# One block of twelve scaled on GpSimd instead of VectorE, and shorter arithmetic for the quantisation scales, in the expert stage of a transformer step

## The chip, the cores and the metric

The kernel runs on one core of a Trainium2 chip. A core has TensorE (matmuls, PE in the profile, with its weight loads as PEld), VectorE (DVE), ScalarE (ACT), GpSimd (POOL) and SyncE (SP, which here only issues DMAs). The engines run their own instruction queues in order and meet at semaphores. The metric is the device time in microseconds (us), as the median of several executions.

## The reference

The input is 512 tokens of 512 numbers. Four blocks follow, each with a residual: a self-attention, a strided cross-attention and an MLP with layer norms; a causal attention; and a last block that takes most of the time. That last block quantises its weights on the fly, runs an attention with 8 query heads and 2 key-value heads, and then a mixture of 8 experts of which each token uses 2:

```python
def qgroup(w):                         # groups of 128 along the row
    w2 = w.reshape(-1, 128)
    wmax, wmin = max(w2, -1), min(w2, -1)
    scales = clip(wmax - wmin, 1e-05, None) / 15
    base = clip(round(-wmin / scales), 0, 15)
    return (clip(round(w2 / scales) + base, 0, 15) - base) * scales
...
for e in range(8):
    up = silu(hn @ qgroup(w1[e]).T) * (hn @ qgroup(w3[e]).T)
    moe = moe + rw[:, e:e + 1] * (up @ qgroup(w2[e]).T)
```

Each expert has 1792 hidden units, so w1, w3 (1792 x 512) and w2 (512 x 1792) of 8 experts go through `qgroup`: 8 x 3 x 1792 x 512 weights in float32.

## The kernel before

The change lies in the last phase, `phase_experts`. The weights come as 112 tiles (`E * FT` = 8 experts x 14 slices of 128 hidden units). A tile is 128 partitions x 12 blocks x 128 numbers: 4 blocks of w1, 4 of w3, 4 of w2. Each block on each partition is one quantisation group. Eight tile buffers (`TILES = 8`) lie in a ring; four of them are part of the tensor `wT`, the other four are named `moe_tile`, so one line of code appears under both names in the profile. SP reloads a buffer as soon as TensorE has transposed what was in it.

The tokens, sorted by expert, fill 15 slots of 128 rows. Slots are worked in pairs: 8 pairs for each of the 14 slices, 112 pairs in all, and every eighth pair has one slot only. Every engine walks the same sequence of ticks; in the steady state one tick handles one tile and one pair. All orders are written out by hand. In tick t VectorE does, in order (`first_half`, `second_half`):

1. add the output of an earlier pair from PSUM (L1588, or the copy L1585 in the first slice);
2. on even ticks part 0 of the scale arithmetic for two tiles at once (128x24 numbers, L1536);
3. the maximum of each group of tile t+6 (L1153, 1536 numbers); on even ticks part 1 (L1540);
4. `round_unit` of tile t+2: min with 15, plus 2^23, over 11 blocks, in one operation (L857, 1408 numbers); it waits for ScalarE's scaling of that tile; on even ticks part 2, a reciprocal (L1542);
5. `own_scale` of tile t+3: VectorE's own block, the twelfth (`OWN = 1`), is multiplied by the inverse scale, and the shift is subtracted (L1558, 128 numbers); on even ticks part 3 (L1544);
6. the minimum of each group of tile t+6 (L1153), split in two at block 6 with the `gate` product of the current pair between (L1577). `GATE_AT` has the block at which the gate comes; for the one-slot pair it is 0, so there the gate comes ahead of an unsplit minimum;
7. on even ticks part 4 (L1546); `own_clip` of tile t+3 (L1566), a max and min over the own block, which waits for `own_scaled`; on even ticks parts 5 (L1548) and 6 (L1550). Part 6 raises `scales_ready`.

Each part from 1 on waits for the part before it through the semaphore `scale_step`.

The other engines around this: ScalarE scales the first 11 blocks of tile t+3 (`scale_groups`, L851, 11 instructions; it waits for `scales_ready`), copies the transposed weights out of PSUM (L1687, L1694), and does the SiLU (L1700) and the copy of the transposed product (L1706). GpSimd takes the tiles in order: `dequantise(u)` waits until tile u is rounded and clipped (semaphore `rounded`, at 2u+2), then does 12 instructions `(w + shift) * scale` (L863, one for each block), which raise `dequantised` after block 8 and after block 12. In tiles 16 to 23 it also issues one indirect DMA each (L1793). TensorE, in tick t, transposes 8 blocks of tile t (psT, L1819), transposes the product of the last pair (psU, L1840), does the hidden matmuls of the current pair (psH, L1832), transposes the last 4 blocks (psV, L1819), and does the output matmuls of the last pair (psY, L1851).

The order on GpSimd before the change, for the tiles from the third on:

```python
for u in range(2, N):
    dequantise(u)
    n = u - NUMBER_FROM
    if 0 <= n < 2 * TT:
        pool.indirect_dma_start(g["row_of"], ...)
```

Of the kernel before, what the change touches and what calls it, by code (L numbers as in the profile page):

```python
# [17 lines left out]
ALU = mybir.AluOpType  # L18
# [21 lines left out]
BLK = 12  # L40
# [7 lines left out]
ROUND = 1.5 * 2.0 ** 23  # L48
ROUND_UP = 2.0 ** 23
W13 = 2 * KC * P  # L50
TWICE = range(2, 5)
TILES = 8
# [773 lines left out]
HI, LO, SCALE, INV, BASE, SHIFT = range(6)  # L826
# [307 lines left out]
class Ring:  # L1134
# [12 lines left out]
    def scales_in(self, u):  # L1147
        return self.scales[u // 2 % 4][:, :, u % 2 * BLK:(u % 2 + 1) * BLK]
# [180 lines left out]


HIDDEN_AT, OUTPUT_AT = 5, 6
GATE_AT = (6, 6, 6, 6, 6, 6, 6, 0)
ROWS_AT, SHARES_AT = 5, 2
NUMBER_FROM, ROWS_KNOWN_AT = 2 * TILES, 5 * TILES
OWN = 1
SCALE_PARTS = 7
STATS, SCALE_LAG, ROUND_LAG = 6, 3, 2


def pair_at(first, tick):  # L1340

    return tick - first if 0 <= tick - first < PAIRS * FT else None
# [7 lines left out]
def phase_experts(nc, g, dram, out):  # L1350
# [5 lines left out]
    with ExitStack() as ctx:  # L1356
# [3 lines left out]
        tile, scales, scales_in = ring.tile, ring.scales, ring.scales_in  # L1360
# [62 lines left out]
        def live(u):  # L1423
            return 0 <= u < N
# [41 lines left out]
        def _(dve):  # L1466
# [63 lines left out]
            def scales_part(pair, part):  # L1530

                s = scales[pair % 4]
                hi, lo, scale, inv, base, shift = (s[:, i, :] for i in (HI, LO, SCALE, INV, BASE, SHIFT))
                if part == 0:
                    dve.wait_ge(extremes_done, 2 * pair + 2)
                    dve.tensor_tensor(scale, hi, lo, ALU.subtract).then_inc(scale_step, 1)  # L1536
                    return
                dve.wait_ge(scale_step, (SCALE_PARTS - 1) * pair + part)
                if part == 1:
                    dve.tensor_scalar(scale, scale, 1e-5, 1.0 / 15.0, ALU.max, ALU.mult).then_inc(scale_step, 1)  # L1540
                elif part == 2:
                    dve.reciprocal(inv, scale).then_inc(scale_step, 1)  # L1542
                elif part == 3:
                    dve.scalar_tensor_tensor(base, lo, -1.0, inv, ALU.mult, ALU.mult).then_inc(scale_step, 1)  # L1544
                elif part == 4:
                    dve.tensor_scalar(base, base, ROUND, ROUND, ALU.add, ALU.subtract).then_inc(scale_step, 1)  # L1546
                elif part == 5:
                    dve.tensor_scalar(base, base, 0.0, 15.0, ALU.max, ALU.min).then_inc(scale_step, 1)  # L1548
                else:
                    dve.tensor_scalar(shift, base, ROUND_UP, -1.0, ALU.add, ALU.mult).then_inc(scales_ready, 1)  # L1550

            def own_scale(u):

                if u % 2 == 0:
                    dve.wait_ge(scales_ready, u // 2 + 1)
                s = scales_in(u)
                for b in range(BLK - OWN, BLK):
                    ins = dve.tensor_scalar(tile[u % TILES][:, b, :], tile[u % TILES][:, b, :], s[:, INV, b:b + 1], s[:, SHIFT, b:b + 1],  # L1558
                                            ALU.mult, ALU.subtract)
                ins.then_inc(own_scaled, 1)  # L1560

            def own_clip(u):

                dve.wait_ge(own_scaled, u + 1)
                w = tile[u % TILES][:, BLK - OWN:, :]
                dve.tensor_scalar(w, w, ROUND_UP, ROUND_UP + 15.0, ALU.max, ALU.min).then_inc(rounded, 1)  # L1566
# [6 lines left out]
            def gate(pair):  # L1573
                n = len(slots_of(pair))
                dve.wait_ge(silu_done, pair + 1)
                wait(dve, up_turned, pair - 1)
                dve.tensor_tensor(up[pair % 2][:, 0:n, :], silu[pair % 2][:, 0:n, :], psH[pair % 2][:, 0:n, 1, :], ALU.mult)\  # L1577
                   .then_inc(gate_done, 1)
# [17 lines left out]
            def extreme(u, which, op, some=slice(0, BLK)):  # L1596
                if live(u) and u >= EARLY:
                    ring.extreme(dve, u, which, op, some)

            def part_of_scales(tick, part):  # L1600
                ahead = tick + STATS - 1
                if live(ahead) and ahead % 2 == 1:
                    scales_part(ahead // 2, part)
# [12 lines left out]
            def second_half(tick):  # L1616
                if live(tick + SCALE_LAG):
                    own_scale(tick + SCALE_LAG)
                part_of_scales(tick, 3)
                pair = pair_at(HIDDEN_AT, tick)  # L1620
                if pair is None:
                    extreme(tick + STATS, LO, ALU.min)
                else:
                    at = GATE_AT[pair % PAIRS]
                    if at > 0:
                        extreme(tick + STATS, LO, ALU.min, slice(0, at))
                    gate(pair)
                    if at < BLK:
                        extreme(tick + STATS, LO, ALU.min, slice(at, BLK))
                part_of_scales(tick, 4)  # L1630
                if live(tick + SCALE_LAG):
                    own_clip(tick + SCALE_LAG)
                part_of_scales(tick, 5)
                part_of_scales(tick, 6)

            def both(tick):
                first_half(tick)
# [25 lines left out]
            for t in range(TT):  # L1663
                dve.wait_ge(gathered[t], 16 * 2)
                for k in range(2):
                    ins = dve.scalar_tensor_tensor(g["x"][:, t, :], picked[:, k, t, :], g["rw"][:, k, t:t + 1], g["x"][:, t, :],
                                                   ALU.mult, ALU.add)
# [83 lines left out]
        @block.gpsimd  # L1751
        def _(pool):

            def residual(t):
                pool.wait_ge(normed, t + 1)
                pool.sem_inc(begun, 1)
                pool.tensor_tensor(g["x"][:, t, :], g["x"][:, t, :], g["a"][:, t, :], ALU.add).then_inc(x_ready, 1)

            def dequantise(u):
                pool.wait_ge(rounded, 2 * u + 2)  # L1760
                pool.sem_inc(begun, 1)
                for blocks in (range(0, 8), range(8, BLK)):
                    dequantise_groups(pool, tile[u % TILES], scales_in(u), blocks).then_inc(dequantised, 1)

            pool.iota(own_row[:, :, :], [[T, 2], [P, TT]], base=0, channel_multiplier=1).then_inc(numbered, 1)
            pool.iota(row_of[:, :], [[P, SLOTS]], base=2 * T, channel_multiplier=1).then_inc(numbered, 1)
            pool.memset(earlier, 1.0).then_inc(ones, 1)
            pool.memset(before, 1.0).then_inc(ones, 1)
            pool.memset(ones_all, 1.0).then_inc(ones, 1)
            pool.wait_ge(ones, 3)  # L1770
            pool.affine_select(out=before, in_=before, compare_op=ALU.is_gt, fill=0.0,
                               base=0, pattern=[[1, P]], channel_multiplier=-1).then_inc(tri, 1)
            pool.iota(slot_int, [[1, SLOTS], [0, E]], base=0, channel_multiplier=0).then_inc(tri, 1)
            pool.affine_select(out=earlier, in_=earlier, compare_op=ALU.is_gt, fill=0.0,
                               base=0, pattern=[[1, E], [-1, E]], channel_multiplier=0).then_inc(tri, 1)
            residual(0)
            residual(1)
            dequantise(0)
            residual(2)
            dequantise(1)  # L1780
            residual(3)
            pool.wait_ge(g["rows_zeroed"], 16)
            pool.wait_ge(placed, 1)
            for t in range(TT):
                for k in range(2):
                    pool.indirect_dma_start(g["sorted_in"], bass.IndirectOffsetOnAxis(g["place"][:, k, t:t + 1], 0),  # L1786
                                            hn[:, t, :], None).then_inc(g["rows_sorted"], 16)
            pool.wait_ge(rows_cleared, 16)
            for u in range(2, N):
                dequantise(u)  # L1790
                n = u - NUMBER_FROM
                if 0 <= n < 2 * TT:
                    pool.indirect_dma_start(g["row_of"], bass.IndirectOffsetOnAxis(g["place"][:, n % 2, n // 2:n // 2 + 1], 0),  # L1793
                                            own_row[:, n % 2, n // 2:n // 2 + 1], None).then_inc(rows_numbered, 16)

            pool.wait_ge(rows_known, 16)
            for s in range(SLOTS):
                pool.wait_ge(y_added, PAIRS * (FT - 1) + s // 2 + 1)
                pool.indirect_dma_start(g["by_token"], bass.IndirectOffsetOnAxis(row_of[:, s:s + 1], 0),
                                        y(s).squeeze(1), None).then_inc(y_stored, 16)  # L1800
# [215 lines left out]
```

## Time and profile before

| | |
|---|---|
| median of 3 runs | 1490.93 us (1490.72 to 1492.51) |
| the profiled execution | 1486.68 us, its span 1484.9 us |
| busy in the span | PE 89%, PEld 63%, DVE 78%, ACT 70%, POOL 58% |
| granted TensorE clock, mean over the span | 0.953 of full speed |
| costliest line of the chain that ended last | DVE, minimum and maximum (L1153): 15% of the span |
| expert ticks | about 675 to 1463 us of the span |

The shares of the span average over unlike stages. The expert ticks fill the second half; there the slices of the page show PE, DVE and ACT at nine tenths and POOL at eight. The rows below are from that half. In a timeline, a row's duration can overlap the next row's start by some 0.08 us, since an engine starts an instruction before the last one has drained; start-to-start differences tell what an instruction takes of its engine's queue.

### The profile page before, as it was taken

To read this page: it belongs to the slowest core of one execution; us is meant where nothing else is said; L and a number is where in the kernel's file an instruction comes from. 1 tells how busy PE (TensorE), PEld (TensorE's weight loads), DVE (VectorE), ACT (ScalarE), POOL (GpSimd) and SP (SyncE) were. 2 spreads that over 40 slices of the span, in tenths; PEclk is the share of its full clock that TensorE was granted. 3 is DMA by queue.
4 is the path that set the end of the run, shared out by engine and by line. 5 is a ranking of instruction groups with operands and counts; after the bars stand their busy time and mean duration, and the time that the engine had idled before them with its cause. 6 is when DMAs were issued, how large, how long until landed. Compare 5 with 4: busy or idle time off the path is not lost.

```text
span 1484.9 us, 26519 instructions
## 1 busy us (share of the span) xinstructions
PE 1320.3 (89%) x7536; PEld 936.7 (63%) x7536; DVE 1160.1 (78%) x2506; ACT 1045.8 (70%) x2621; POOL 864.6 (58%) x1747
## 2 busy tenths in 40 slices
PE   7898688799788878995799999999999999999993
PEld 3565355477445534854577777777777777777772
DVE  2686266788635547868999999999999999999833
ACT  1675365577345524736699999999999999999930
POOL 1355144366222302326778988778888888888852
PEclk9999899899899989996799999999999999999997
DMA  9020441443010000223534534333333333333114
GB/s 332 25 91 2 137 149 47 132 127 128 1 57 16 1 8 0 86 86 108 183 116 119 118 119 127 115 121 128 116 120 129 111 125 128 111 125 128 44 43 149
DMA packets 64982, 148.78 MB, mean 100 GB/s; under 512 B 11280, under 2 KB 34320, under 8 KB 64720
## 3 DMA queue, kind: packets, MB, share of 16 engines
q1 hardware_dynamic: 62752, 141.11, 29.3%
q0 software_dynamic: 2096, 6.04, 1.1%
q8 instruction: 65, 1.06, 0.3%
q14 instruction: 69, 0.57, 0.1%
HBM read 136.11 MB, written 11.02 MB: 99 GB/s over the span
## 4 chain that ended last, share of the span: by engine, by line
DVE 26%; PE 8%; ACT 8%; POOL 7%; issue 6%; DMA 0%; DVEq 0%; SPq 0%; POOLq 0%; ACTq 0%
DVE scales L1153 15%; POOL moe_tile L863 5%; ACT moe_tile L851 5%; PE moe_psH L1832 3%; DVE wT L857 2%; DVE oT_all L1588 2%; PE moe_psY L1851 2%; PE moe_psY L1866 1%; DVE moe_tile L857 1%; ACT moe_weights L1687 1%; POOL wT L863 1%; DVE moe_up L1577 1%; PE moe_psT L1819 1%; POOL sorted_in L1786 1%; ACT wT L851 1%
## 5 line engine op out<-in xcount | busy, mean ns | idle before, releaser
L863 POOL TENSOR_SCALAR moe_tile<-moe_tile,scales 128x128 f32<-128x128 f32 x672 | 304.8, 468 | 68.1 <-DVE moe_tile L857 67.9
L863 POOL TENSOR_SCALAR wT<-wT,scales 128x128 f32<-128x128 f32 x672 | 293.8, 451 | 57.6 <-DVE wT L857 57.2
L851 ACT ACTIVATE moe_tile<-moe_tile,scales 128x128 f32<-128x128 f32 x616 | 252.5, 493 | 24.8 <-DVE scales L1550 24.8
L851 ACT ACTIVATE wT<-wT,scales 128x128 f32<-128x128 f32 x616 | 252.1, 492 | 23.9 <-DVE scales L1550 23.9
L1832 PE MATMUL moe_psH<-moe_weights,wT 128*128 x840 | 216.8, 381 | 0.8 <-issue 0.8
L1832 PE MATMUL moe_psH<-moe_weights,moe_later 128*128 x840 | 215.6, 379 | 0.0
L1851 PE MATMUL moe_psY<-moe_weights,a 128*128 x420 | 201.5, 599 | 10.0 <-ACT a L1706 7.3
L1153 DVE TENSOR_REDUCE scales<-moe_tile 128x6 f32<-128x768 f32 (+1 forms) x164 | 202.4, 1234 | 0.2 <-issue 0.2
L1153 DVE TENSOR_REDUCE scales<-wT 128x12 f32<-128x1536 f32 (+1 forms) x149 | 200.2, 1344 | 0.0
L1832 PEld LDWEIGHTS moe_psH<-moe_weights,moe_later 128*128 128x128 f32 x840 | 159.7, 190 | 21.6
L1832 PEld LDWEIGHTS moe_psH<-moe_weights,wT 128*128 128x128 f32 x840 | 150.9, 190 | 17.7 <-issue 1.7
L1687 ACT ACTIVATE moe_weights<-moe_psT 128x1024 f32<-128x1024 f32 x112 | 113.0, 1009 | 17.9 <-PE moe_psT L1819 17.9
L1851 PEld LDWEIGHTS moe_psY<-moe_weights,a 128*128 128x128 f32 x420 | 71.4, 190 | 63.7 <-issue 63.3
L450 POOL TENSOR_SCALAR sa_shifted<-sa_shifted,sa_row_inv 128x512 f32<-128x512 f32 x64 | 47.3, 758 | 78.7 <-DVE sa_row_inv L442 78.7
L450 POOL TENSOR_SCALAR attn_shifted<-attn_shifted,attn_row_inv 128x128 f32<-128x128 f32 (+3 forms) x64 | 32.8, 532 | 91.7 <-DVE attn_row_inv L442 91.7
L1819 PEld LDWEIGHTS moe_psT<-ident,wT 128*128 128x128 f32 x448 | 55.0, 147 | 43.9 <-issue 28.8
L1819 PE MATMUL moe_psT<-ident,wT 128*128 128x128 f32 x448 | 61.7, 284 | 15.3 <-POOL wT L863 14.3
L1819 PEld LDWEIGHTS moe_psT<-ident,moe_tile 128*128 128x128 f32 x448 | 53.0, 143 | 32.4 <-issue 27.9
L1588 DVE TENSOR_TENSOR oT_all<-oT_all,moe_psY 128x1024 f32<-128x1024 f32 x52 | 63.0, 1211 | 4.6 <-PE moe_psY L1851 4.4
L1694 ACT ACTIVATE moe_weights<-moe_psV 128x512 f32<-128x512 f32 x112 | 66.2, 591 | 0.2
L450 POOL TENSOR_SCALAR ca_shifted<-ca_shifted,ca_row_inv 128x256 f32<-128x256 f32 x64 | 31.4, 510 | 59.0 <-DVE ca_row_inv L442 59.0
L473 ACT ACTIVATE sa_shifted<-sa_shifted,sa_least 128x512 f32<-128x512 f32 x64 | 45.7, 715 | 27.4 <-DVE sa_least L431 26.9
(405 smaller groups left out, 2764.6 us busy)
## 6 DMA issues: line engine op xcount, KB each, us to landing
wT<-w_moe_dram SPq DMA_DIRECT2D x56, 768.0 KB, 4.4
moe_tile<-w_moe_dram SPq DMA_DIRECT2D x56, 768.0 KB, 4.3
wT<-enc_dram SPq DMA_DIRECT2D x16, 512.0 KB, 7.3
mlp_raw<-w_mlp_dram SPq DMA_DIRECT2D x32, 256.0 KB, 3.5
blocks<-w_attn_dram SPq DMA_DIRECT2D x16, 320.0 KB, 2.9
sorted_in<-causal SPq DMA_DIRECT2D x1, 3840.0 KB, 21.9
wT<-key_mask_dram SPq DMA_DIRECT2D x1, 2048.0 KB, 13.2
w_v<-ca_wkv_dram SPq DMA_DIRECT2D x4, 512.0 KB, 3.6
```

Source lines behind the costliest of these rows:

```text
L450: pool.tensor_scalar(p, p, self.row_inv[:, u:u + 1], 1.0, ALU.mult, ALU.mult).then_inc(self.probs_ready, 1)
L473: act.activation(p, p, ACT.Exp, bias=self.least[:, u:u + 1], scale=-1.0, accum_out=self.row_sum[:, u:u + 1]).then_inc(self.exps_done, 1)
L851: ins = act.activation(out[:, b, :], w[:, b, :], ACT.Relu, bias=s[:, BASE, b:b + 1], scale=s[:, INV, b:b + 1])
L857: return dve.tensor_scalar(w, w, 15.0, ROUND_UP, ALU.min, ALU.add)
L863: ins = pool.tensor_scalar(w[:, b, :], w[:, b, :], s[:, SHIFT, b:b + 1], s[:, SCALE, b:b + 1], ALU.add, ALU.mult)
L1153: ins = dve.tensor_reduce(self.scales_in(u)[:, which, some], self.tile[u % TILES][:, some, :], AXX, op)
L1588: ins = dve.tensor_tensor(mine, mine, psY[:, 0:len(some), :], ALU.add)
L1687: act.activation(weights[:, at:at + W13].rearrange("p (c two n) -> p two c n", c=KC, two=2), psT[:, :, :].rearrange("p two (c n) -> p two ...
L1694: act.activation(weights[:, w2_at(f, e):w2_at(f, e) + D], psV[:, :], ACT.Copy).then_inc(w2_ready, 1)
L1819: ins = pe.transpose(to, tile[u % TILES][:, b, :], g["ident"][:, :])
L1832: ins = pe.matmul(psH[pair % 2][:, n, :, :].rearrange("p a n -> p (a n)"), tokens[c][:, s * P:(s + 1) * P], weights[:, ds(here + c * 2 * P ...
L1851: ins = pe.matmul(psY[:, n, :], upT[:, s, :], weights[:, ds(here + w2_at(f, 0), D)], start=True, stop=True)
```

## The change

VectorE's own block of the tiles 0 to 15 is scaled by VectorE as before. From tile 16 on (`POOL_FROM = 2 * TILES`) VectorE skips it, and GpSimd scales the block of tile u+2 right after `dequantise(u)`, with the same operation on the same 128 numbers; it waits for `scales_ready` and raises `own_scaled`, for which VectorE's `own_clip` waits as before. The scale arithmetic for two tiles goes from seven dependent operations to six: the sign and the lower bound of `base` are taken by a min in the product, and the rounding comes with the shift of 2^23. ScalarE's `base` is now written last. The gate of the one-slot pair comes after six blocks of the minimum, as for the other pairs.

```diff
-GATE_AT = (6, 6, 6, 6, 6, 6, 6, 0)
+GATE_AT = (6, 6, 6, 6, 6, 6, 6, 6)
...
-SCALE_PARTS = 7
+POOL_FROM = 2 * TILES
+SCALE_PARTS = 6
...
                 elif part == 3:
-                    dve.scalar_tensor_tensor(base, lo, -1.0, inv, ALU.mult, ALU.mult).then_inc(scale_step, 1)
+                    dve.scalar_tensor_tensor(base, lo, 0.0, inv, ALU.min, ALU.mult).then_inc(scale_step, 1)
                 elif part == 4:
-                    dve.tensor_scalar(base, base, ROUND, ROUND, ALU.add, ALU.subtract).then_inc(scale_step, 1)
-                elif part == 5:
-                    dve.tensor_scalar(base, base, 0.0, 15.0, ALU.max, ALU.min).then_inc(scale_step, 1)
+                    dve.tensor_scalar(shift, base, -15.0, ROUND_UP, ALU.max, ALU.subtract).then_inc(scale_step, 1)
                 else:
-                    dve.tensor_scalar(shift, base, ROUND_UP, -1.0, ALU.add, ALU.mult).then_inc(scales_ready, 1)
+                    dve.tensor_scalar(base, shift, ROUND_UP, -1.0, ALU.add, ALU.mult).then_inc(scales_ready, 1)
 
             def own_scale(u):
 
+                if u >= POOL_FROM:
+                    return
                 if u % 2 == 0:
                     dve.wait_ge(scales_ready, u // 2 + 1)
...
                     own_clip(tick + SCALE_LAG)
                 part_of_scales(tick, 5)
-                part_of_scales(tick, 6)
...
+            def own_scale(u):
+
+                pool.wait_ge(scales_ready, u // 2 + 1)
+                s = scales_in(u)
+                for b in range(BLK - OWN, BLK):
+                    ins = pool.tensor_scalar(tile[u % TILES][:, b, :], tile[u % TILES][:, b, :], s[:, INV, b:b + 1],
+                                             s[:, SHIFT, b:b + 1], ALU.mult, ALU.subtract)
+                ins.then_inc(own_scaled, 1)
+
             def dequantise(u):
...
             for u in range(2, N):
                 dequantise(u)
+                if live(u + 2) and u + 2 >= POOL_FROM:
+                    own_scale(u + 2)
                 n = u - NUMBER_FROM
```

## Rows read from the trace of the kernel before

**Rows 1.** Stretches: length, busy us and instructions by engine, TensorE clock, DMA.
```profile
800.00:850.00 50.00, 47.98 (x239) 36.74 (x238) 49.68 (x81) 44.79 (x109) 46.67 (x94) 1.00 0.56 112
...
1000.00:1100.00 100.00, 98.75 (x503) 76.48 (x501) 99.35 (x173) 95.23 (x231) 81.29 (x184) 1.00 0.35 119
...
1400.00:1440.00 40.00, 40.00 (x199) 30.84 (x198) 14.69 (x28) 24.23 (x55) 28.52 (x55) 1.00 0.07 27
```

**Rows 2.** DVE timeline, two ticks: start us, us, operation, idle before and releaser.
```profile
1041.78 0.33 DVE L1558 TENSOR_SCALAR moe_tile<-moe_tile,scales 128x128 f32<-128x128 f32 x1
1042.04 0.94 DVE L1153 TENSOR_REDUCE scales<-wT 128x6 f32<-128x768 f32 x1
1042.98 0.42 DVE L1577 TENSOR_TENSOR moe_up<-wT,moe_psH 128x256 f32<-128x256 f32 x1
...
1044.18 0.22 DVE L1566 TENSOR_SCALAR moe_tile<-moe_tile 128x128 f32<-128x128 f32 x1
...
1047.28 0.88 DVE L857 TENSOR_SCALAR moe_tile<-moe_tile 128x1408 f32<-128x1408 f32 x1
1048.09 0.29 DVE L1542 RECIPROCAL scales<-scales 128x24 f32<-128x24 f32 x1
1048.30 0.24 DVE L1558 TENSOR_SCALAR moe_tile<-moe_tile,scales 128x128 f32<-128x128 f32 x1
1048.46 0.17 DVE L1544 SCALAR_TENSOR_TENSOR scales<-scales 128x24 f32<-128x24 f32 x1
1049.03 0.29 DVE L1577 TENSOR_TENSOR moe_up<-moe_silu,moe_psH 128x128 f32<-128x128 f32 x1 [0.40 <-ACT moe_silu L1700]
1049.23 1.75 DVE L1153 TENSOR_REDUCE scales<-wT 128x12 f32<-128x1536 f32 x1
...
1051.11 0.17 DVE L1548 TENSOR_SCALAR scales<-scales 128x24 f32<-128x24 f32 x1
1051.31 0.24 DVE L1550 TENSOR_SCALAR scales<-scales 128x24 f32<-128x24 f32 x1
```

**Rows 3.** DVE timeline, two rounds, two and eight ticks after that of 1047.28.
```profile
1060.05 0.88 DVE L857 TENSOR_SCALAR wT<-wT 128x1408 f32<-128x1408 f32 x1
...
1099.72 0.88 DVE L857 TENSOR_SCALAR moe_tile<-moe_tile 128x1408 f32<-128x1408 f32 x1
```

**Rows 4.** PE timeline, one tick's groups and the next tick's first.
```profile
1041.69 0.60 PE L1819 MATMUL moe_psV<-ident,wT 128*128 128x128 f32 x4
1042.13 1.88 PE L1851 MATMUL moe_psY<-moe_weights,a 128*128 x4
1043.85 1.04 PE L1819 MATMUL moe_psT<-ident,moe_tile 128*128 128x128 f32 x8
1044.72 0.38 PE L1840 MATMUL moe_psU<-ident,moe_up 128*128 128x128 f32 x2
1044.94 1.03 PE L1832 MATMUL moe_psH<-moe_weights,wT 128*128 x4
...
1046.67 0.60 PE L1819 MATMUL moe_psV<-ident,moe_tile 128*128 128x128 f32 x4
```

**Rows 5.** POOL timeline: runs of dequantising instructions and one indirect DMA.
```profile
815.23 1.02 POOL L1793 DMA_INDIRECT row_of<-moe_own_row,place  x1 [0.16 <-issue]
817.16 5.15 POOL L863 TENSOR_SCALAR wT<-wT,scales 128x128 f32<-128x128 f32 x12 [0.91 <-DVE wT L857]
...
1048.37 5.29 POOL L863 TENSOR_SCALAR moe_tile<-moe_tile,scales 128x128 f32<-128x128 f32 x12 [1.09 <-DVE moe_tile L857]
1055.34 5.91 POOL L863 TENSOR_SCALAR moe_tile<-moe_tile,scales 128x128 f32<-128x128 f32 x12 [1.68 <-DVE moe_tile L857]
```

**Rows 6.** DVE, grouped by line and shape, 800 to 1400 us: busy us, mean ns.
```profile
L1566 DVE TENSOR_SCALAR wT<-wT 128x128 f32<-128x128 f32 x46 | 12.4, 270 | 0.0
```

**Rows 7.** DVE timeline beside GpSimd's indirect DMAs.
```profile
811.70 0.57 DVE L1566 TENSOR_SCALAR wT<-wT 128x128 f32<-128x128 f32 x1
...
815.82 1.12 DVE L857 TENSOR_SCALAR wT<-wT 128x1408 f32<-128x1408 f32 x1
```

## The prediction

> **What bounds the kernel now.** First read the stretches by engine [rows 1]. From 1000 to 1100 us VectorE is busy 99.35 of 100 us, TensorE 98.75, ScalarE 95.23, GpSimd 81.29. A busy TensorE says little by itself, since the ends of matmuls are modelled, so the next view is its timeline [rows 4], read from start to start. The transposes psT take 1043.85 to 1044.72, 0.87 us; psU 0.22; two groups of hidden matmuls, as a one-slot pair needs them, 1.73 (1044.94 to 1046.67), so 3.46 for a two-slot pair; psV 0.44 (1041.69 to 1042.13); psY 1.72 (1042.13 to 1043.85). A two-slot tick is 6.71 us of TensorE's queue, a one-slot tick 6.71 - 1.73 - 0.86 - 0.11 = 4.01, and eight ticks (seven and one) 51.0 us.
>
> The chip took longer. The round at 1047.28 and the one eight ticks later at 1099.72 lie 52.44 us apart [rows 2, 3]. So TensorE has 1.4 us to spare in 52.44, ScalarE at most 5% (2.5 us), VectorE under 1% [rows 1]. VectorE sets the pace, with TensorE close behind. GpSimd waits for it: 1.09 and 1.68 us idle ahead of a run of dequantising, for the round [rows 5].
>
> After the last minima VectorE is idle most of the time (14.69 of 40 us busy) while TensorE is busy for all of it [rows 1]. That tail is TensorE's own, and it only shifts. So the change can act from the first tiles to about tile 107: 11.4 groups of eight ticks from tile 16 on.
>
> **The change part by part, for eight ticks.**
>
> *Own scaling leaves VectorE.* On odd ticks it goes from 1041.78 to 1042.04, 0.26 us, and the minimum behind it can start at once: 4 x 0.26 = 1.04. On even ticks it has 0.16 (1048.30 to 1048.46), but stands between the reciprocal and part 3, which needs its result. The reciprocal starts at 1048.09 and lasts 0.29; with some 0.03 to be seen, part 3 can start at about 1048.41. So only 0.05 of the 0.16 is won (bounds 0 and 0.16; I take 0.05 for the reciprocal's own duration): 4 x 0.05 = 0.20 [rows 2].
>
> *One part fewer.* Parts 5 and 6 follow each other with nothing between: 1051.11 to 1051.31, 0.20 us. The new part 5 stands behind the clip, which hides its wait for part 4 as before. 4 x 0.20 = 0.80 [rows 2]. It also holds on the few even ticks ahead of tile 16.
>
> *The gate of the one-slot pair.* It waits 0.40 us for the SiLU [rows 2]. Behind half a minimum (0.94, as at 1042.04 to 1042.98) the SiLU has been done for some 0.5 us. The split costs one more instruction: twice some 0.9 against 1.75. I take 0.30 (bounds 0.40 if the split is free, 0 if the gate now holds up psU).
>
> VectorE needs 1.04 + 0.20 + 0.80 + 0.30 = 2.3 us less: 50.1 in eight ticks, if nothing new holds it. That is under TensorE's 51.0, so the full 2.3 can't be had.
>
> *Own scaling comes to GpSimd.* Twelve instructions of this shape take 5.15 us, so a thirteenth adds 0.43 [rows 5]. The trace has no GpSimd instruction that multiplies and then subtracts; I price it as its neighbour, which differs only in the two operations. GpSimd is not free when VectorE rounds. A round starts at 1060.05 inside the run of 1055.34 to 1061.25, and that run takes 5.91, 0.76 more than the shortest [rows 3, 5]. A small operation of VectorE beside a run costs about 0.07 (5.29 against 5.15, for two of them). Now the run mostly ends before the next round; with a thirteenth instruction it starts 1.09 after the round's start and ends at 1.09 + 5.58 = 6.67, past the next round at about 6.4. So I count the round into every tick: 5.58 + 0.76 + 0.07 = 6.41, 51.3 us for eight ticks. That is GpSimd's demand with no idle time, and the largest of the three.
>
> *The new wait.* `own_clip` now waits for GpSimd. Behind it on VectorE stand the last parts, the next add, the maximum and the next round; ScalarE waits for the scales and GpSimd for the round. The block of tile u+2 is done 6.67 after round u; the clip that needs it comes one tick (6.4) later and stands just ahead of part 5, some 3.7 us after its round (1051.11 against 1047.28), so at 10.1. Cover: 3.4 us on even ticks. On odd ticks the clip comes 0.81 + 2.40 - 0.26 = 2.95 after the round (round to next instruction, own scaling at 1041.78 to clip at 1044.18, less the own scaling): cover 2.7 [rows 2]. It hides as long as GpSimd is not that far behind. Waiting for the scales costs GpSimd nothing, since they are written by 1051.55 and the run ends at 1053.66 [rows 2, 5].
>
> *Tiles 16 to 23.* There GpSimd also issues a DMA each, 0.16 + 1.02 or more [rows 5], and is busy 46.67 of 50 us [rows 1]. The idle 3.3 us is just what eight more instructions take (3.4), and now the rounds fall into its runs as well. No gain there; I take a loss of 1.5 (bounds: a gain of 1.4 if GpSimd's lag is all absorbed, a loss of 4 if each of the eight ticks also pays 0.5 for a round).
>
> *Sum.* I take 51.4 for eight ticks: the largest demand, 51.3, and 0.1 because three engines within 0.5 us of each other don't mesh perfectly. Gain 52.44 - 51.4 = 1.04, over tiles 24 to 107 (10.4 groups) 10.8 us. Minus 1.5 for tiles 16 to 23, plus 1.0 for the five or so even ticks before (0.20 each): 10.3 us. The profiled execution took 1486.68, its span 1484.9; 1486.68 - 10.3 = 1476.4. The median of the runs lies 4.25 above the profiled execution, so on the median's scale 1490.93 - 10.3 = 1480.6.
>
> **A rule against it.** VectorE's clip takes 0.22 us undisturbed and 0.270 on average, so beside GpSimd it loses 0.05, and part 5 at 1051.11 took 0.17 in the middle of a run of GpSimd's [rows 2, 5, 6]. The Trainium skill (SBUF — State Buffer, "SBUF: two separate sides") states that a VectorE operation in a two-port mode and a GpSimd operation exclude each other, and that whoever starts first has the shared ports for its whole instruction. The rows show the exclusion, 0.76 for a round, but not the whole-instruction hold of VectorE: starts at random in 0.43 us would lose 0.21 each, four times the measured 0.05. The time that it would give is the last rival below.
>
> **The rivals.**
>
> *TensorE becomes the bound.* GpSimd's run ends before the round often enough, or lags into its 3 us of cover, and TensorE's 51.0 is all that counts. For it: TensorE is at 98.75% [rows 1]. Against: 5.58 + 1.09 is more than a tick. Gain 1.44 x 11.4 + 1.0 = 17.4: 1473.5. Chance 0.20.
>
> *GpSimd takes back all that VectorE gives.* It decides at 6.55 a tick, 0.14 above my 6.41: two more small holds a tick, or a dearer thirteenth instruction. Then GpSimd falls behind until the clip waits for it, and idle time shows on VectorE ahead of L1566. Time 1488 to 1493, as before. For it: GpSimd would have no idle time left. Against: its runs are very even, 5.15 to 5.29 where no round falls in. Chance 0.17.
>
> *VectorE is held by GpSimd: slower.* Now the round finds GpSimd idle; after the change it meets an instruction under way. The price is seen beside the DMAs: a clip of 0.57 instead of 0.22, a round of 1.12 instead of 0.88 [rows 2, 7]. If every round loses 0.24 and each of eight clips and eight parts 0.35, eight ticks lose 7.5; at half of that VectorE needs 50.1 + 3.75 = 53.9, 1.4 more than now, over 10.4 groups 15 us, less the 1.0 early and with 1.5 for tiles 16 to 23: about 1506. It decides from 0.29 us of new holds a tick. Against: the average hold of a clip is 0.05, with GpSimd busy four fifths of the time. Chance 0.12. Held for the whole instruction of GpSimd, 24 operations (eight rounds, eight clips, eight parts) would lose 0.21 each, 5.0, less some 0.8 that they lose now: 54.3, 1.9 more than before, and 1511 in all. Chance 0.04, since the clips speak against it. This is the mechanism that the SBUF page of the Trainium skill describes.
>
> **How the numbers follow.** My forecast, GpSimd's queue as the new bound, has 0.47, TensorE's bound 0.20, no change 0.17, slower by holds 0.16 together. The predicted time is 1480.6. About 0.2% (3 us) is what a measurement can tell from no change: faster 0.67, same 0.17, slower 0.16. My case alone reaches from 1476 (eight ticks in 51.0, tiles 16 to 23 free) to 1486 (51.8, and the loss of 4). The range takes in TensorE's bound and no change: 1471 to 1493. Above it lie the holds.
>
> **What would show it.** Right: VectorE at 95 to 98% in the steady stretch, GpSimd at 95% or more by the same view, rounds 51.2 to 51.6 apart over eight ticks, runs of 13 instructions in some 6.3 us with almost no idle ahead of them, no L1558 after tile 15, and L1550 one part shorter. Part 3's start tells whether the reciprocal takes the own block's place: 0.3 after the reciprocal's. Wrong: idle time ahead of L1566 of over 0.2 us a tick (the clip waits for GpSimd); L857 at over 1.0 us on average (the round is held); TensorE with no waits and eight ticks in 51.0 (the forecast is too careful); or ticks at tile 16 to 23 well over 7.2 us.

## The result, and the profile after

The kernel became slower: 1508.99 us median (1505.2 to 1515.22) against 1490.83, a ratio of 1.0134 with a 95% interval of 1.0099 to 1.0169. The profiled execution took 1511.83 us, its span 1510.0. The forecast was 1480.6, with a range up to 1493.

The stretches come first again: length, then busy us by engine in the order PE, PEld, DVE, ACT, POOL.

```profile
800.00:850.00 50.00, 44.66 (x217) 33.04 (x215) 45.35 (x65) 42.01 (x102) 48.61 (x88) 1.00 0.48 101
...
1000.00:1100.00 100.00, 97.02 (x483) 73.59 (x482) 93.08 (x149) 91.94 (x225) 100.00 (x192) 1.00 0.35 119
```

Beside [rows 1], VectorE has gone from 99.35 to 93.08 and GpSimd from 81.29 to 100.00. GpSimd has no idle time at all in the second stretch. Two rounds of VectorE eight ticks apart say what that costs:

```profile
1019.93 0.88 DVE L857 TENSOR_SCALAR wT<-wT 128x1408 f32<-128x1408 f32 x1
...
1074.03 0.88 DVE L857 TENSOR_SCALAR wT<-wT 128x1408 f32<-128x1408 f32 x1
```

They lie 54.10 us apart, where [rows 2, 3] had 52.44. GpSimd's timeline shows why:

```profile
1016.36 0.78 POOL L1765 TENSOR_SCALAR wT<-wT,scales 128x128 f32<-128x128 f32 x1
1017.13 5.98 POOL L863 TENSOR_SCALAR moe_tile<-moe_tile,scales 128x128 f32<-128x128 f32 x12
1023.10 0.78 POOL L1765 TENSOR_SCALAR wT<-wT,scales 128x128 f32<-128x128 f32 x1
1023.88 5.97 POOL L863 TENSOR_SCALAR wT<-wT,scales 128x128 f32<-128x128 f32 x12
```

Each row starts where the last one ended. From one own scaling to the next it is 6.74 us, 53.9 in eight ticks. The twelve dequantising instructions take 5.97, which is the 5.15 of [rows 5], one round (0.76) and some 0.06. The thirteenth, on line 1765, takes 0.78 where 0.43 was forecast. The mean of all of them is the same, as the group by line and shape from 800 to 1400 us shows (busy us, mean ns, idle before):

```profile
L1765 POOL TENSOR_SCALAR moe_tile<-moe_tile,scales 128x128 f32<-128x128 f32 x44 | 34.5, 784 | 0.0
L1765 POOL TENSOR_SCALAR wT<-wT,scales 128x128 f32<-128x128 f32 x43 | 33.7, 783 | 0.0
```

The chain of waits on the page, which went through VectorE for 26% of the span before, now goes through GpSimd:

```profile
POOL 44%; PE 8%; issue 2%; DVE 2%; DMA 1%; ACT 0%; SPq 0%; POOLq 0%; DVEq 0%
```

Tiles 16 to 23, with an indirect DMA each, go at some 8.0 us a tick (8.05 from 819.73 to 827.78):

```profile
819.73 0.79 POOL L1765 TENSOR_SCALAR moe_tile<-moe_tile,scales 128x128 f32<-128x128 f32 x1
820.69 1.08 POOL L1805 DMA_INDIRECT row_of<-moe_own_row,place  x1 [0.18 <-issue]
821.83 5.96 POOL L863 TENSOR_SCALAR wT<-wT,scales 128x128 f32<-128x128 f32 x12
827.78 0.79 POOL L1765 TENSOR_SCALAR moe_tile<-moe_tile,scales 128x128 f32<-128x128 f32 x1
```

From the round of tile 16 to that of tile 32 it took 116.3 us, 107.9 before: 8.4 us lost. From tile 32 to tile 104, nine times eight ticks, the mean is 54.01 for eight ticks, 52.44 before: 14.1 us lost. Together 22.5 of the 25.2 by which the two profiled executions differ (1511.83 - 1486.68). The medians differ by 18, since the profiled execution of before was among the fastest and that of after among the slower ones.

VectorE now waits for GpSimd ahead of the clip (L1568). These are the waits from 800 to 1400 us: total us, times, longest. Together they are 28.4 us, some 0.3 a tick, and the prediction had named over 0.2 as a sign of being wrong.

```profile
DVE wT L1568 <- POOL wT L1765: 14.8, 30, 1.6
...
DVE moe_tile L1568 <- POOL moe_tile L1765: 13.6, 28, 1.6
```

### The profile page after: what moved, and what is told of

It reads as the page before. It is cut to its first block, busy times and chain, and to the rows that moved or that the text cites. A ratio compares the mean times of both kernels' runs of the same rounds, so it can differ in the third digit from the quotient of the medians.

```text
span 1510.0 us, 26487 instructions
## 1 busy us (share of the span) xinstructions
PE 1329.6 (88%) x7536; PEld 935.8 (62%) x7536; DVE 1146.7 (76%) x2366; ACT 1047.3 (69%) x2621; POOL 998.7 (66%) x1843
## 4 chain that ended last, share of the span: by engine, by line
POOL 44%; PE 8%; issue 2%; DVE 2%; DMA 1%; ACT 0%; SPq 0%; POOLq 0%; DVEq 0%
POOL wT L863 19%; POOL moe_tile L863 19%; PE moe_psH L1844 3%; POOL wT L1765 2%; POOL moe_tile L1765 2%; PE moe_psY L1863 1%; PE moe_psY L1878 1%; POOL row_of L1805 1%; POOL sorted_in L1796 1%; PE moe_psT L1831 1%; PE moe_psY L1823 0%; DMA moe_weights<-by_token 0%; PE moe_psV L1831 0%; DVE x L1667 0%; PE moe_psU L1852 0%
## 5 line engine op out<-in xcount | busy, mean ns | idle before, releaser
L863 POOL TENSOR_SCALAR wT<-wT,scales 128x128 f32<-128x128 f32 x672 | 331.0, 502 | 8.4 <-DVE wT L857 8.1
L863 POOL TENSOR_SCALAR moe_tile<-moe_tile,scales 128x128 f32<-128x128 f32 x672 | 329.1, 499 | 10.9 <-DVE moe_tile L857 10.7
L1153 DVE TENSOR_REDUCE scales<-wT 128x6 f32<-128x768 f32 (+1 forms) x161 | 202.2, 1256 | 0.4 <-DMA wT<-w_moe_dram 0.4
L1831 PE MATMUL moe_psT<-ident,moe_tile 128*128 128x128 f32 x448 | 59.7, 277 | 7.3 <-POOL moe_tile L863 6.5
```

Of the source, the lines that this page charges most:

```text
L863: ins = pool.tensor_scalar(w[:, b, :], w[:, b, :], s[:, SHIFT, b:b + 1], s[:, SCALE, b:b + 1], ALU.add, ALU.mult)
L1153: ins = dve.tensor_reduce(self.scales_in(u)[:, which, some], self.tile[u % TILES][:, some, :], AXX, op)
L1831: ins = pe.transpose(to, tile[u % TILES][:, b, :], g["ident"][:, :])
```

## The experiments

Two theories were set against each other. A: the pair of operations, multiply then subtract, is dear on GpSimd, and its queue of thirteen instructions sets the pace. Against it: B, the place is dear (the instruction stands where VectorE holds the shared ports or the scales are late); C, VectorE's own edits cost something; D, the loss comes through the new wait of the clip.

**The pair of operations by itself.** Into the first phase, on arrays that nothing else uses:

```diff
...
+            kinds = ((ALU.add, ALU.mult), (ALU.mult, ALU.subtract), (ALU.mult, ALU.add),
+                     (ALU.subtract, ALU.mult), (ALU.mult, ALU.mult), (ALU.add, ALU.subtract))
+            for n, (first, second) in enumerate(kinds):
+                for at, width in ((0, P), (P, P), (2 * P, T)):
+                    pool.tensor_scalar(found[:, n, at:at + width], trial[:, 0:width], point[:, 0:1], point[:, 1:2], first, second)
+            for at, width in ((0, P), (P, P), (2 * P, T)):
+                pool.tensor_scalar(found[:, 6, at:at + width], trial[:, 0:width], 1.0, 1.0, ALU.mult, ALU.subtract)
...
```

> The kernel before with 21 more GpSimd instructions in the first phase, where VectorE does little: tensor_scalar on 128x128 (twice) and 128x512 numbers with two pointer scalars, for six pairs of operations, and multiply-subtract with two constants. Theory A: multiply-subtract takes about 775 ns at 128 numbers, add-multiply and perhaps others 430; the wide form shows whether the difference is by number or by instruction (0.35 us more, or 1.4). Theory B: all pairs take about 430 here.

The program took 1502.1 us in its one execution, which says nothing of the pairs; their rows do. Single instructions from GpSimd's timeline, in order of time (start us, us). They are add-multiply; multiply-subtract, narrow and wide; multiply-add; subtract-multiply, narrow and wide; multiply-multiply, narrow and wide; add-subtract, narrow and wide; and, on line 273, multiply-subtract with two constants, narrow and wide.

```profile
5.79 0.46 POOL L271 TENSOR_SCALAR start_found<-start_trial,start_point 128x128 f32<-128x128 f32 x1
...
7.42 0.86 POOL L271 TENSOR_SCALAR start_found<-start_trial,start_point 128x128 f32<-128x128 f32 x1
...
9.26 2.07 POOL L271 TENSOR_SCALAR start_found<-start_trial,start_point 128x512 f32<-128x512 f32 x1
11.31 0.44 POOL L271 TENSOR_SCALAR start_found<-start_trial,start_point 128x128 f32<-128x128 f32 x1
...
13.26 0.80 POOL L271 TENSOR_SCALAR start_found<-start_trial,start_point 128x128 f32<-128x128 f32 x1
...
14.83 2.07 POOL L271 TENSOR_SCALAR start_found<-start_trial,start_point 128x512 f32<-128x512 f32 x1
16.88 0.45 POOL L271 TENSOR_SCALAR start_found<-start_trial,start_point 128x128 f32<-128x128 f32 x1
...
17.75 0.77 POOL L271 TENSOR_SCALAR start_found<-start_trial,start_point 128x512 f32<-128x512 f32 x1
18.51 0.81 POOL L271 TENSOR_SCALAR start_found<-start_trial,start_point 128x128 f32<-128x128 f32 x1
...
20.08 2.07 POOL L271 TENSOR_SCALAR start_found<-start_trial,start_point 128x512 f32<-128x512 f32 x1
22.13 0.65 POOL L273 TENSOR_SCALAR start_found<-start_trial 128x128 f32<-128x128 f32 x1
...
23.36 1.92 POOL L273 TENSOR_SCALAR start_found<-start_trial 128x512 f32<-128x512 f32 x1
```

Every tried pair with a subtract in it, first or second, takes 0.80 to 0.86 at 128 numbers and 2.07 at 512. The narrow pairs of adds and multiplies shown take 0.44 to 0.46, and the wide multiply-multiply 0.77. Three instructions beside two stretches of normalising operations of VectorE (7.48 to 8.59 and 11.34 to 12.64 us) took longer than their like and are left out: a second narrow multiply-subtract (0.98), a second narrow multiply-add (0.61) and the wide multiply-add (0.93); the 0.86 lies beside the first of them too. So the price is by number: (2.07 - 0.80) / 384 = 3.3 ns each against (0.77 - 0.45) / 384 = 0.8 ns. With constants it is the same for each number, (1.92 - 0.65) / 384 = 3.3 ns. Theory B has nothing left to explain: the instruction is as dear far from the loop.

**The same change with only the operation swapped.**

```diff
-                                             s[:, SHIFT, b:b + 1], ALU.mult, ALU.subtract)
+                                             s[:, SHIFT, b:b + 1], ALU.mult, ALU.add)
```

> The change as it is, but GpSimd adds the shift where it has to subtract it, so the own block of each tile from 16 on comes out wrong; nothing else differs from the changed kernel, no further operation on VectorE. Theory A, the pair of operations is the whole loss: GpSimd at 12 x 0.429 + 0.43 + 0.76 + 0.07 = 6.41 us a tick, eight ticks in 51.3 to 51.6, 1479 to 1483. Theory B, the place or the wait: 1505 or more.

1480.5 us median, ratio 0.9959 (0.9940 to 0.9977). GpSimd's timeline, then two rounds eight ticks apart and the stretch of 1000 to 1100 us:

```profile
1038.54 1.15 POOL L1765 TENSOR_SCALAR moe_tile<-moe_tile,scales 128x128 f32<-128x128 f32 x1
...
1044.89 0.44 POOL L1765 TENSOR_SCALAR moe_tile<-moe_tile,scales 128x128 f32<-128x128 f32 x1
1046.32 5.24 POOL L863 TENSOR_SCALAR moe_tile<-moe_tile,scales 128x128 f32<-128x128 f32 x12 [0.98 <-DVE moe_tile L857]
```

```profile
1051.78 0.99 DVE L857 TENSOR_SCALAR moe_tile<-moe_tile 128x1408 f32<-128x1408 f32 x1
...
1103.22 0.99 DVE L857 TENSOR_SCALAR moe_tile<-moe_tile 128x1408 f32<-128x1408 f32 x1
```

```profile
1000.00:1100.00 100.00, 99.85 (x506) 77.28 (x505) 97.88 (x158) 96.08 (x235) 94.03 (x203) 1.00 0.35 120
```

The thirteenth instruction takes 0.44 where no round falls into it and 1.15 where one does; in the changed kernel the round fell into the twelve instead. GpSimd waits for rounds again, and eight ticks take 51.44. One word of the diff turns a loss of 18 us into a gain of 6.

**Multiply and add with a negated copy of the shift,** so that the block comes out as it should. VectorE makes the copy with one more operation for two tiles:

```diff
                 else:
+                    dve.tensor_scalar(hi, shift, -1.0, None, ALU.mult)
                     dve.tensor_scalar(base, shift, ROUND_UP, -1.0, ALU.add, ALU.mult).then_inc(scales_ready, 1)
...
-                                             s[:, SHIFT, b:b + 1], ALU.mult, ALU.subtract)
+                                             s[:, HI, b:b + 1], ALU.mult, ALU.add)
```

> GpSimd multiplies and adds (a negated copy of the shift, made by one more 128x24 operation of VectorE for two tiles) instead of multiplying and subtracting; all else is the changed kernel. Theory A, the pair of operations is what is dear: the own scaling falls from 775 ns start to start to about 430, GpSimd's tick from 6.76 to about 6.41 us, eight ticks from 54.1 to 51.3 or 51.6, the time to 1478 to 1486, faster than before the change. Theory B, the place is what is dear (it stands where VectorE's operations hold the shared ports or where it waits for the scales): it stays at 775 and the time at about 1509.

1484.11 us, ratio 0.9970 (0.9954 to 0.9987): faster than before the change by 0.3%. From the round of tile 32 to that of tile 104 the mean for eight ticks is 51.9; the means of the runs below are taken the same way.

**All own blocks on VectorE again,** the six parts and the gate alone:

```diff
-POOL_FROM = 2 * TILES
+POOL_FROM = E * FT
```

> The changed kernel with all own blocks scaled by VectorE again, so six parts and the later gate alone. Theory A, the loss is all GpSimd's: eight ticks go from 52.44 to about 51.3 (0.80 for the part, 0.30 for the gate), the time to 1477 to 1481. Theory C, the shorter arithmetic or the later gate costs something itself (a wait for the reciprocal, psU late): 1488 or more.

1473.78 us, ratio 0.9898 (0.9873 to 0.9923), some 3 us under what was expected. This is the lowest median of the study, and it beats both versions. Rounds eight ticks apart, and the stretch:

```profile
1101.94 0.88 DVE L857 TENSOR_SCALAR wT<-wT 128x1408 f32<-128x1408 f32 x1
...
1153.28 0.88 DVE L857 TENSOR_SCALAR wT<-wT 128x1408 f32<-128x1408 f32 x1
```

```profile
1000.00:1100.00 100.00, 99.84 (x509) 77.42 (x509) 99.36 (x174) 96.88 (x235) 82.51 (x188) 1.00 0.37 126
```

51.34 us in eight ticks, 1.10 less than before, which is the 0.80 and 0.30 that the edits on VectorE were priced at. Theory C is out.

**The six parts without the gate:**

```diff
-GATE_AT = (6, 6, 6, 6, 6, 6, 6, 6)
+GATE_AT = (6, 6, 6, 6, 6, 6, 6, 0)
```

(beside the edit of the run above)

> Six parts alone: the scaling stays on VectorE and the one-slot pair's gate comes first again. Theory A: 0.80 us of eight ticks, 51.6 where the kernel before has 52.44; 1477 to 1482, and the gate is worth the other 0.3 us in eight ticks (3.4 us in all). If the gate is worth nothing: the same as with both, 1472 to 1476.

1475.36 us, ratio 0.9937 (0.9917 to 0.9958); eight ticks take 51.66. That is 0.78 under the kernel before, and the gate takes away another 0.32. The median is just under what was expected; it and that of the run above, which also has the gate, stand against different sets of runs of the kernel before, and the intervals of their ratios overlap.

**The move alone,** added to the kernel before, with its seven parts and its gate:

```diff
...
+                if live(u + 2) and u + 2 >= POOL_FROM:
+                    own_scale(u + 2)
...
```

> The kernel before with the own scaling moved to GpSimd alone: seven parts, the gate as before. Theory A, GpSimd's queue sets the pace at 13 instructions (12 x 0.429 + 0.775 + 0.76 + 0.07 = 6.76 us a tick): 1505 to 1513, the same as the whole change, since VectorE's other savings are hidden. Theory C, what VectorE saves or loses still counts: 12 us more than the whole change, about 1520.

1507.92 us, ratio 1.0129 (1.0102 to 1.0157), with GpSimd busy all the time:

```profile
1000.00:1100.00 100.00, 97.60 (x490) 74.85 (x489) 97.29 (x154) 92.95 (x227) 100.00 (x196) 1.00 0.36 120
```

So the 15 us or so that the other edits are worth without the move (the ratio of 0.9898 above) were in the change, and none of them shows while GpSimd sets the pace. Eight ticks take 53.3 here on average, a little under the 54.0 of the whole change. The thirteenth instruction takes the same 0.78; the twelve are busy for 5.91 us of a tick instead of 6.00, with fewer of them lengthened. Why they are fewer is open.

**One more GpSimd instruction that nobody waits for,** in the kernel before:

```diff
...
                 dequantise(u)
+                if live(u + 2) and u + 2 >= 2 * TILES:
+                    wait(pool, spared, u + 2 - 2 * TILES)
+                    pool.tensor_scalar(spare[:, :], g["ident"][:, :], g["ident"][:, 0:1], g["ident"][:, 1:2], ALU.mult, ALU.subtract).then_inc(spared, 1)
...
```

> The kernel before, VectorE unchanged, with one more GpSimd instruction after each tile from the fifteenth on that nobody waits for: multiply then subtract on a 128x128 array of its own. Theory A, GpSimd's queue alone sets the pace: the same 6.76 us a tick as with the moved block, 54.1 us in eight ticks, 1505 to 1512. Theory D, the loss comes through the new wait of the clip, which this kernel does not have: the instruction fits into GpSimd's idle time, 1489 to 1496.

1509.59 us, ratio 1.0154 (1.0126 to 1.0183). With `ALU.add, ALU.mult` in its place:

> As the run above, with add then multiply. Theory A: 12 + 1 instructions at 0.43 and the round are 6.41 us a tick, under the 6.55 that VectorE needs: 1487 to 1495, with some us lost at tiles 16 to 23. Theory D: the same. If a thirteenth instruction of any kind saturates GpSimd: 1505 or more.

1492.35 us, ratio 1.0035 (1.0017 to 1.0052). With the cheap pair GpSimd keeps idle time and VectorE sets the pace as before:

```profile
1000.00:1100.00 100.00, 98.70 (x500) 76.62 (x500) 99.42 (x174) 93.71 (x228) 90.43 (x198) 1.00 0.35 119
```

Here are GpSimd's timeline with the subtracting instruction, and the waits from 1000 to 1300 us:

```profile
1038.20 0.78 POOL L1794 TENSOR_SCALAR moe_spare<-ident 128x128 f32<-128x128 f32 x1
1038.97 5.98 POOL L863 TENSOR_SCALAR wT<-wT,scales 128x128 f32<-128x128 f32 x12
1044.95 0.78 POOL L1794 TENSOR_SCALAR moe_spare<-ident 128x128 f32<-128x128 f32 x1
```

```profile
PEld moe_psT L1823 <- POOL moe_tile L863: 31.6, 23, 2.4
```

The same 6.75 us a tick and the same loss, and no clip waits for anything: the lag comes out at TensorE instead, which waits for dequantised tiles. So the clip's wait in the changed kernel only tells where a saturated GpSimd is felt first. Theory D is out.

**The move from tile 26 on,** after the indirect DMAs:

```diff
-POOL_FROM = 2 * TILES
+POOL_FROM = 2 * TILES + 10
```

> The changed kernel with the own blocks going to GpSimd from tile 26 on, after its indirect DMAs. Theory A: the stretch of the DMAs is 8 to 9 us dearer in the changed kernel than before, because GpSimd has no room there at all; without it 1499 to 1502. If the lag of that stretch is made up later anyway: 1506 or more.

1498.25 us, ratio 1.0075 (1.0048 to 1.0103): 10.7 us less than the whole change. The same edit with multiply and add:

> Multiply and add on GpSimd, and only from tile 26 on. Theory A: the stretch of tiles 16 to 31 loses 5.4 us less (110.5 us in sixteen ticks against 105.2 with the scaling left on VectorE), 1478 to 1480, still above 1473.8 with the scaling left on VectorE, since eight ticks stay at 51.8 against 51.35: the move itself is worth less than nothing once the shorter arithmetic and the gate are in.

1478.74 us, ratio 0.9939 (0.9917 to 0.9961). The first is 0.75 us under the range that theory A gave, the second inside it: the tiles with a DMA had no room for a thirteenth instruction of either price. Eight ticks take 51.8 in the second on average, so also without that stretch the move doesn't beat the 51.34 with all own blocks on VectorE.

## Why the prediction was wrong, point by point

**The step that failed** is "a thirteenth adds 0.43", with "I price it as its neighbour, which differs only in the two operations". The two operations are the price: 0.775 from start to start. With it the prediction's own sum is 5.15 + 0.775 + 0.76 + 0.07 = 6.755 us a tick, 54.0 in eight ticks, and 54.0 was measured. The break-even was named, 0.14 us above the forecast ("a dearer thirteenth instruction"); the instruction was 0.35 dearer. The term had no bounds: its only source was a neighbour with another pair of operations. The rival with the right mechanism, GpSimd taking back all that VectorE gives, was given 1488 to 1493, "as before", but past its break-even nothing stops the loss there.

**What bounds the kernel, and that GpSimd would be next,** was right. So was the round inside every run (5.97 for twelve), part 3 at 0.32 behind the reciprocal, as these rows of the changed kernel show, and the clip's cover as long as GpSimd keeps up (with the operation swapped, no clip is seen to wait for GpSimd from 1000 to 1300 us):

```profile
1034.66 0.29 DVE L1543 RECIPROCAL scales<-scales 128x24 f32<-128x24 f32 x1
1034.98 0.18 DVE L1546 SCALAR_TENSOR_TENSOR scales<-scales 128x24 f32<-128x24 f32 x1
```

**VectorE's savings** came out in number where they were tried without the move: 0.78 against 0.80 for the part, 0.32 against 0.30 for the gate. That VectorE alone paid them isn't shown, since from 1000 to 1100 us the chain of waits goes through TensorE for some 73% and 77% in these two kernels.

**The sum for a thirteenth instruction at 0.43** came out in number in the run with the swapped operation: 51.44 against 51.4 in eight ticks, 1480.5 against 1480.6 us. That is luck, since another mechanism gave it. GpSimd was to have no idle time, and is busy 94.03 of 100 us: the round was counted into every tick, and falls into 48 of the 72 from tile 32 on. The chain of waits from 1000 to 1100 us, by line, hardly goes through GpSimd there (first line). In the run with all own blocks on VectorE it goes through TensorE for some 77% (second line):

```profile
by line: DVE scales L1153 29.7%; issue 17.9%; ACT wT L851 9.3%; POOL moe_tile L863 6.1%; ACT moe_weights L1688 5.4%; DVE moe_tile L857 5.2%; DVE oT_all L1590 4.8%; ACT moe_tile L851 4.3%; DVE wT L857 3.5%; DVE moe_up L1579 3.2%; ACT wT L170
```

```profile
by line: PE moe_psH L1844 39.2%; PE moe_psY L1863 20.7%; DVE scales L1153 10.4%; PE moe_psT L1831 8.7%; issue 5.9%; PE moe_psV L1831 4.9%; DVE moe_tile L857 3.2%; PE moe_psU L1852 3.1%; DVE moe_up L1579 1.4%; DVE scales L1537 0.6%; DVE wT L
```

TensorE's demand, summed to 51.0 from the spacings of [rows 4], seems to be about 51.35, where eight ticks end in that kernel. Whether TensorE alone holds the last 0.3 us, or its meshing with VectorE at 99.4%, is not settled. And the move gained nothing even with the cheap pair (51.44 against 51.34). The prediction's own terms say so: 52.44 - 0.80 - 0.30 = 51.34 without the move, against its 51.4 with it.

**Tiles 16 to 23** were to lose 1.5 us. With the cheap pair the sixteen ticks from tile 16 lose 3.0 (110.9 against 107.9), with the dear one 8.4.

**The rival by holds** forecast 1506 to 1511, and 1509 came. It was still wrong. If VectorE were held all the time it would be busy; it is at 93%, and its round takes 0.91 us on average from tile 26 on, against 0.88 before. Before that, in the stretch of the DMAs, three rounds (tiles 19, 21 and 25) took 2.50. These holds cost nothing, since the next clip still had to wait for GpSimd:

```profile
815.63 2.50 DVE L857 TENSOR_SCALAR wT<-wT 128x1408 f32<-128x1408 f32 x1
...
820.55 0.23 DVE L1568 TENSOR_SCALAR moe_tile<-moe_tile 128x128 f32<-128x128 f32 x1 [0.36 <-POOL moe_tile L1765]
```

A time that fits is no proof of its mechanism. Two readings behind this rival were off. The clip of 0.57 in [rows 7] lies beside a run of dequantising (809.85 to 815.06), not beside a DMA. And the argument against holds for a whole instruction took starts at random: of the 93 clips of the kernel before from 790 to 1400 us, 52 start in the last 0.06 us of a GpSimd instruction or at its end. Its conclusion stands all the same: 18 start 0.11 us into one and, but for one, take 0.41, so they lose 0.19 where the whole instruction would cost 0.32.

The Trainium skill (GPSIMD Engine Reference, "3.1 Elementwise — side-by-side cycle accounting") says "For k ≤ 2 the body is RD/WR-port-bound at 1.03 cyc/elem" and doesn't say what k counts. Read as operations, and with the 1.2 GHz of the same section, an estimate from that figure is 0.86 ns for each number. The wide multiply-multiply agrees with 0.8 ns. The pairs with a subtract, also two operations, don't: 3.3 ns.

## What to carry to other kernels

An instruction moved to another engine is a new instruction: price it by its exact operations, and measure it alone if no row has them. Before moving work to an engine because it is idle, add up its whole queue for a tick, with what excludes it from its ports, and see how much dearer the one unknown may be before that sum passes the pace of the kernel. Here 0.14 us was all there was. Rewriting the subtraction as an addition takes the loss away, and leaving the block where it was is better still. Before pricing a whole change, sum its other parts without the move.

## What the runs showed of the hardware

On GpSimd, a `tensor_scalar` in float32 with a subtract as either of its two operations took 0.78 to 0.81 us at 128x128, in the loop or beside an idle VectorE, and 2.07 at 128x512, against 0.45 and 0.77 for multiply-multiply. With two constants in place of pointers, multiply-subtract took 0.65. And the exclusion between GpSimd and VectorE is uneven: a run of GpSimd loses 0.76 us to a round that falls into it, while the rounds themselves were on average only 0.03 us longer from tile 26 on, with GpSimd busy all the time. It is not always so little: the three rounds of 2.50 us beside unbroken runs of GpSimd lost 1.62 each, and why they were held that long is open.
